# Turning and copying a pair's score maxima earlier in a place, in a two-layer gated attention and expert kernel

## The chip, the cores and the metric

The kernel runs on one core of one Trainium2 chip. The metric is the device time of one execution in microseconds (us), the median of several runs. The engines are TensorE (PE in the profile, PEld for its weight loads), VectorE (DVE), ScalarE (ACT), GpSimd (POOL) and SyncE (SP, which here only issues DMAs).

## The reference, cut to what matters

The input x has 128 sequences of 128 tokens of 256 features; a context of the same shape gives keys and values.

```python
x = x + tanh(g_xattn[0]) * attention0(layernorm(x), ctx, ctx, mask0)        # 16 heads of 16, softmax over 128 keys
x = x + tanh(g_ffn[0])   * ffn0(layernorm(x))                               # 8 experts of width 64, the best one per token
x = x + tanh(g_xattn[1]) * attention1(layernorm(x) @ q_w, ctx @ k_w, ctx @ v_w, mask1)
x = x + tanh(g_ffn[1])   * (shared_swiglu(layernorm(x)) + top2_of_8_experts(layernorm(x)))
```

Both attentions are a softmax with its row maximum subtracted: `probs = exp(scores - max(scores)) / sum`, `att = probs @ v`.

## The kernel before

**Groups, turns, places, units.** Four sequences make a group (32 groups). Five programs, one per engine, run the same skeleton: `turns` runs `run_turn(i, ...)` for i = -2 to 32, those from 1 to 29 as a hardware loop. A turn has 32 *places* (`for p in range(SLOTS)`). In a full turn places 0 to 15 hold the 16 *units* of attention 0 of group i+1 and places 16 to 31 the 16 units of attention 1 of group i; a unit is four heads of one sequence. Between the steps of the units each place carries a hand-written share of other work: projections, layer norms, turning of activations, the first feed-forward layer, the shared part and the dispatch of the second.

**One unit's way through the engines.** A unit p is in work over seven places:

- place p: PE `scores` (L780, behind a mask product L775 in attention 0) into the one bank `SQ`; it waits for `max_done` of the unit before, since the bank is single. DVE `maxima` (L1397) reduces it to four negated maxima a row in `negmax`.
- once per two units: PE `turn_maxima` (L788) turns the eight maxima of a pair into `maxT`, 8 rows of 128; DVE `copy_maxima` (L1402) copies them into `mT`.
- place p+3 (`ST_LAG`): PE `scores_turned` (L800 mask product in attention 0, L804 four products that add the maxima from `mT`, L807 the scores with keys on the rows) into one of two banks `ST`. It waits for `mt_ready` of its pair and for `exp_done` of the unit two before.
- place p+4: ACT `exponentials` (L1137, L1139). Place p+5: POOL `low_probabilities` (L640).
- place p+6 (`AV_LAG`): PE `values` (L825, twelve narrow products a unit) into `O`, which is in the bank `OB`. The four units of a sequence fill `O`; then DVE `divide` (L1380, L1384, L1385) reads it one place later and raises `o_read`. The first unit of the next sequence waits for `o_read` before it writes.

`maxT` is a strip of that same bank `OB`, so PE must not write it while DVE reads `O`, and `values` must not write `O` while DVE copies `maxT`. In the kernel before this needed no wait of its own: `turn_maxima` for the pair (p-2, p-1) was PE's last step of each even place p, behind `values`, and `scores` of place p+1 did not touch the bank. DVE's `copy_maxima` was likewise the last step of its even place. The pair is first used one place later: `scores_turned` in place p+1 (the unit p-2) waits for it.

**Order inside a place.** Each engine works strictly in the order of its program. PE in place p: `scores(p)`, `scores_turned(p-3)`, the place's other work, `values(p-6)`, and, p even, `turn_maxima(p-1)`. DVE in place p: `divide` (in places 2, 6, 10, ... 30), `maxima(p)`, the place's other work, and, p even, `copy_maxima`. The other work of DVE that the prediction names: `ffn0_split` (L1416, L1418: two instructions for each of four blocks, in places 1 and 2), the low parts of keys, queries and context (L1337), `gate_rows` (L1486 to L1494 in place 20), `swiglu_product` (L1425, L1429). On PE: `ffn0_second` (L913, L916) in places 3 and 4, `shared_first` (L835), `shared_second` (L941), `turn` (L753), `turn_context` (L760, places 19 and 21). On POOL: `dispatch` (L661, eight indirect DMAs in places 17 to 24), `shared_low` (L653), `add_attention` (L648), and `inverse_std` (L625 to L632) in place 24, which ACT's `normalise` (L1153) and PE's `turn` in place 25 wait for.

SP's queue stacks the queries of attention 1 in place 12 to 15 (L482) for the scores of place 16.

After the turns the routed experts run tile by tile (L1055 to L1082), and the outputs are gathered and added; the change does not touch that part.

Of the kernel before, what the change touches and what calls it, by code (L numbers as in the profile page):

```python
# [17 lines left out]
SEQS = 4  # L18
# [6 lines left out]
HT0 = 4  # L25
# [74 lines left out]
def build(nc, a, out):  # L100
# [12 lines left out]
    with ExitStack() as ctx:  # L113
# [621 lines left out]
        def _(pe):  # L735
# [45 lines left out]
                                       start=(l == 1 and t == 0 and e == 0), stop=True, skip_group_check=True)  # L781
                mm.then_inc(s_ready[l].by(u), 1)

            def turn_maxima(l, g, u):

                k = u // 2
                pe.wait_ge(max_done[l].sem, max_done[l].at(g, u))
                pe.transpose(maxT, negmax[:, k % 2, :], idb[:, :]).then_inc(t_ready[l].by(k), 1)  # L788

            def scores_turned(l, g, v, two_before):  # L790
                s, j = divmod(v, 4)
                tok = slice(s * P, (s + 1) * P)
                bank = ST[v % 2]
                k = v // 2
                pe.wait_ge(mt_ready[l].sem, mt_ready[l].at(g, k))
                if two_before:
                    l_, g_, v_ = two_before
                    pe.wait_ge(exp_done[l_].sem, exp_done[l_].at(g_, (v_, 1)))
                if l == 0:
                    pe.matmul(ps[:, bank, :].rearrange("p (n q) -> p n q", n=4), maskb[:, s, :],  # L800
                              idb[:, :].unsqueeze(1).to_broadcast([P, 4, P]), start=True, stop=False,
                              skip_group_check=True)
                for c in range(4):
                    pe.matmul(by_heads(bank)[:, c // 2, c % 2, :], pick[:, 4 * (v % 2) + c, :], mT[:, k % 2, :],  # L804
                              start=(l == 1 and c == 0), stop=False, skip_group_check=True)
                for t in range(KT):
                    mm = pe.matmul(by_heads(bank)[:, t, :, :], KS[l][:, j, t, tok], QS[l][:, j, :, t, tok],  # L807
                                   start=False, stop=True, skip_group_check=True)
                mm.then_inc(st_ready[l].by(v), 1)

            def values(l, g, v, seq_before):
                s, j = divmod(v, 4)
                if v == 0:
                    vn, c = ("v0", 0) if l == 0 else ("v1", 1)
                    pe.wait_ge(lo[vn].sem, lo[vn].at(g, c))
                pe.wait_ge(plo_done[l].sem, plo_done[l].at(g, v))
                if j == 0 and seq_before:
                    l_, g_, s_ = seq_before
                    pe.wait_ge(o_read[l_].sem, o_read[l_].at(g_, s_))
                for t in range(KT):  # L820
                    for e in range(2):
                        c = t * 2 + e
                        h = 8 * t + 2 * j + e
                        for n, (pp, pv) in enumerate(PARTS):
                            mm = pe.matmul(O[:, h, :], (PH, PL)[pp][:, v % 4, c * P:(c + 1) * P],  # L825
                                           V[l][pv][:, s * HEADS + h, :],
                                           start=(j == 0 and c == 0 and n == 0), stop=(n == 2),
                                           skip_group_check=True)
                mm.then_inc(av_done[l].by(v), 1)
# [76 lines left out]
                          tokT[:, :], start=False, stop=True, skip_group_check=True).then_inc(e_g1.by(n), 1)  # L906

            def ffn0_second(g, n):
                pe.wait_ge(e_lo.sem, e_lo.at(g, n))
                for s in range(SEQS):  # L910
                    tok = slice(s * P, (s + 1) * P)
                    if n == 0:
                        pe.matmul(y(s, F[0]), tokT[:, tok], b2[:, :], start=(s % 2 == 0), stop=False,  # L913
                                  skip_group_check=True)
                    for m, (ph_, pw) in enumerate(PARTS):
                        mm = pe.matmul(y(s, F[0]), (HH, HL)[ph_][:, n, tok], w(pw, "W2", n, 0, D),  # L916
                                       start=False, stop=(n == HT0 - 1 and m == 2), skip_group_check=True)
                    if n == HT0 - 1 and s % 2:
                        mm.then_inc(e_sums.by(s // 2), 1)
# [26 lines left out]
            def run_turn(i, l0, l1, pre, f1):  # L946
                def at(p):
                    return unit(i, p, l0, l1, f1)

                for p in range(SLOTS):  # L950
                    if at(p):
                        scores(*at(p), at(p - 1))
                    if at(p - ST_LAG):
                        scores_turned(*at(p - ST_LAG), at(p - ST_LAG - 2))
                    if l1:
                        if p in (1, 2):

                            pe.wait_ge(e_act.sem, e_act.at(i, p))
                            keys(i, p - 1)
                        if p in (3, 4):  # L960
                            ffn0_second(i, 2 * p - 6)
                            ffn0_second(i, 2 * p - 5)
                        if p in (5, 6):
                            pe.wait_ge(lo["k"].sem, lo["k"].at(i, p - 5))
                            kept_values(i, p - 5)
                        if p == 7:
                            pe.wait_ge(resid["b"].sem, resid["b"].at(i, SEQS - 1))
                            count_keys(i)
                        if p == 8:
                            pe.wait_ge(lo["v1"].sem, lo["v1"].at(i, 1))  # L970
                            turn(i, "c", xn, (T, T + 1))
                        if p == 10:
                            queries(i, 0)
                            queries(i, 1)
# [57 lines left out]
                            push_others(3)  # L1032
                    if at(p - AV_LAG):
                        l, g, v = at(p - AV_LAG)
                        if v >= 4:
                            values(l, g, v, (l, g, v // 4 - 1))
                        elif l == 0:
                            values(l, g, v, (1, i - 1, SEQS - 1) if f1 else None)
                        elif p < AV_LAG:
                            values(l, g, v, (l, g, v // 4 - 1) if v >= 4 else None)  # L1040
                        else:
                            values(l, g, v, (0, i + 1, SEQS - 1) if l0 else None)
                    if p % 2 == 0 and at(p - 1):
                        turn_maxima(*at(p - 1))

            turns(run_turn, pe.Fori)

# [229 lines left out]
        def _(dve):  # L1277
# [238 lines left out]
            def run_turn(i, l0, l1, pre, f1):  # L1516
# [7 lines left out]
                for p in range(SLOTS):  # L1524
# [6 lines left out]
                        divide(1, i, (p - 26) // 4, link_c)  # L1531
                    if at(p):
                        maxima(*at(p))
                    if f1 and p in (3, 7):
                        measure_one(1, i - 1, 2 + (p - 3) // 4, link_d)
                    if l0 and p in (11, 15, 19, 23):
# [77 lines left out]
                    if l0:  # L1614
                        if p == 26:
                            turned_low(i + 1, "b", XT, (T, T + 1))
                        if p == 28:
                            top1_rows(i + 1, link_b)
                    if p % 2 == 0 and at(p - 1):
                        l, g, u = at(p - 1)  # L1620
                        copy_maxima(l, g, u // 2)

            turns(run_turn, dve.Fori)

# [132 lines left out]
```

## Time and profile before

| | |
|---|---|
| median of 3 runs | 4636.92 us (4634.05 to 4638.38) |
| the profiled execution, its own time | 4634.45 us |
| its span, first to last instruction | 4632.7 us |
| mean granted TensorE clock over the span | 0.909 |
| PE, DVE, ACT, POOL busy, share of the span | 76%, 62%, 52%, 57% |

A row of instructions gives its line, engine, operation, output and inputs, and behind the bar what ended the idle time just before it. In the lists by time the first column is the start in us from the span's start, the second the duration, and a bracket the idle time before it and its releaser. A full turn is shown by the one that begins at 1265.4 us and ends at 1378.1 us (112.7 us); the other full turns of the loop look like it.

### The profile page before, as it was taken

What the parts mean: (1) busy time and instruction counts of PE and PEld (TensorE: products, weight loads), DVE (VectorE), ACT (ScalarE), POOL (GpSimd) and SP (SyncE); (2) the same over time, 40 slices, a digit from 0 to 9 for tenths busy, and PEclk for the clock granted to TensorE, in tenths of its full rate; (3) what the DMA queues carried; (4) which work ended last, traced back from release to release, by engine and by line L of the source; (5) the groups of instructions that cost most, each with busy time, mean ns of one, the idle gap of its engine ahead of it and who ended that gap; (6) DMA issues with size and microseconds to landing.
All of it is one profiled execution on the core that took longest, in us unless ns stands there. A gap on an engine that the chain in (4) does not pass through costs nothing. (4 is left out here: it accounts for less than half of the span.)

```text
span 4632.7 us, 116039 instructions
## 1 busy us (share of the span) xinstructions
PE 3528.1 (76%) x40080; PEld 2669.0 (58%) x40081; DVE 2893.5 (62%) x8100; ACT 2413.2 (52%) x4287; POOL 2650.1 (57%) x3097
## 2 busy tenths in 40 slices
PE   1888888888888888888888888888888749999000
PEld 0566666666666666666666666666666537777000
DVE  2666666666666666666666666666666555555333
ACT  1666555656555555555666656555565425555000
POOL 3456555555555555555555555555555555554776
PEclk9999999999999999999999999999999879999555
DMA  4333333333323333333233323333332134444666
GB/s 157 84 89 82 87 88 87 82 82 82 82 82 82 87 88 84 82 82 82 82 82 82 82 82 82 84 86 87 87 83 71 46 119 147 145 148 141 194 201 192
DMA packets 291134, 462.13 MB, mean 100 GB/s; under 512 B 39974, under 2 KB 164668, under 8 KB 289596
## 3 DMA queue, kind: packets, MB, share of 16 engines
q1 hardware_dynamic: 252220, 350.18, 27.1%
q0 software_dynamic: 38400, 104.91, 7.7%
q8 instruction: 346, 5.67, 0.5%
q14 instruction: 168, 1.38, 0.1%
HBM read 257.82 MB, written 178.26 MB: 94 GB/s over the span
## 5 line engine op out<-in xcount | busy, mean ns | idle before, releaser
L640 POOL TENSOR_TENSOR prob<-prob 128x512 f16<-128x512 f32 x1024 | 1199.6, 1182 | 301.2 <-ACT prob L1139 297.6
L1397 DVE TENSOR_REDUCE negmax<-ps 128x4 bf16<-128x512 f32 x1024 | 699.1, 683 | 459.8 <-PE ps L780 444.9
L1137 ACT ACTIVATE prob<-ps,lnP 128x512 f32<-128x512 f32 x1024 | 701.4, 685 | 404.8 <-PE ps L807 403.7
L1139 ACT ACTIVATE prob<-ps,lnP 128x512 f16<-128x512 f32 x1024 | 705.2, 689 | 0.0
L804 PE MATMUL ps<-mT,pick 128*128 128x128 bf16 x4096 | 421.9, 229 | 129.8 <-DVE mT L1402 120.9
L825 PE MATMUL ps<-V_h,prob 128*128 128x17 f16 x8192 | 468.4, 172 | 24.2 <-DVE att L1385 17.8
L825 PEld LDWEIGHTS ps<-V_h,prob 128*128 128x128 f16 x8192 | 423.1, 97 | 87.8 <-issue 46.2
L804 PEld LDWEIGHTS ps<-mT,pick 128*128 128x128 bf16 x4096 | 303.6, 103 | 232.5 <-issue 138.6
L780 PE MATMUL ps<-key_stack,query_stack 128*128 128x128 f16 x4096 | 416.7, 227 | 9.9 <-DMA query_stack<-queries_laid_out 5.2
L807 PE MATMUL ps<-query_stack,key_stack 128*128 128x256 f16 x2048 | 414.4, 286 | 0.0
L825 PE MATMUL ps<-V_l,prob 128*128 128x17 f16 x4096 | 408.9, 171 | 0.0
L648 POOL TENSOR_TENSOR x_after_c<-att,x_after_b 128x256 f32<-128x256 f32 x128 | 93.0, 726 | 540.7 <-DVE att L1385 540.7
L716 POOL DMA_INDIRECT x_after_a<-slot_rows,ridx x272 | 257.5, 947 | 225.7 <-PE ps L1055 179.0
L800 PE MATMUL ps<-idb,mask_bias 128*128 128x512 bf16 x512 | 201.7, 394 | 213.6 <-DVE mT L1402 194.2
L825 PEld LDWEIGHTS ps<-V_l,prob 128*128 128x128 f16 x4096 | 338.1, 97 | 25.6
L653 POOL TENSOR_TENSOR hid<-hid 128x256 f16<-128x256 f32 x256 | 172.2, 673 | 307.1 <-ACT hid L1173 304.3
L780 PEld LDWEIGHTS ps<-key_stack,query_stack 128*128 128x128 f16 x4096 | 286.4, 100 | 95.4 <-issue 16.3
L1173 ACT ACTIVATE hid<-hid 128x256 f16<-128x256 f32 x256 | 106.7, 417 | 385.1 <-DVE hid L1429 385.1
L753 PE MATMUL ps<-id,xn 128*128 128x128 f32 x768 | 171.5, 328 | 177.7 <-ACT xn L1153 173.7
L728 POOL DMA_INDIRECT key_stack<-ydram,yidx x256 | 247.4, 966 | 101.1 <-issue 84.6
L835 PE MATMUL ps<-XD_h,WH 128*128 128x256 f16 x1024 | 283.5, 277 | 2.2 <-DVE hid L1429 2.1
L661 POOL DMA_INDIRECT slot_rows<-xd,slot_i x256 | 257.9, 1007 | 46.8 <-issue 44.5
(281 smaller groups left out, 9525.1 us busy)
## 6 DMA issues: line engine op xcount, KB each, us to landing
query_stack<-queries_laid_out SPq DMA_DIRECT2D x384, 128.0 KB, 4.0
key_stack<-keys_laid_out SPq DMA_DIRECT2D x192, 256.0 KB, 3.8
ydram<-x_ln SPq DMA_DIRECT2D x136, 256.0 KB, 2.1
x_ln<-in_x SPq DMA_DIRECT2D x32, 512.0 KB, 3.8
ctx_in<-in_ctx SPq DMA_DIRECT2D x32, 512.0 KB, 3.8
queries_laid_out<-Q_h SPq DMA_DIRECT2D x64, 256.0 KB, 2.5
queries_laid_out<-Q_l SPq DMA_DIRECT2D x64, 256.0 KB, 2.7
x_in<-in_x SPq DMA_DIRECT2D x32, 512.0 KB, 5.5
```

Of the source, the lines that this page charges most:

```text
L640: pool.tensor_tensor(PL[:, v % 4, :], P32[:, v % 4, :], PH[:, v % 4, :], ALU.subtract)\
L661: pool.indirect_dma_start(slot_rows[:, :], bass.IndirectOffsetOnAxis(slot_i[:, c:c + 1], 0), xd[:, s, :].bitcast(I32), None).then_inc(scat ...
L716: pool.indirect_dma_start(r_in[i % 2][:, h_, :].bitcast(I32), None, slot_rows[:, :], bass.IndirectOffsetOnAxis(ridx[:, h_, i:i + 1], 0))\
L728: pool.indirect_dma_start(c_y[i % 2][:, c, :], None, ydram[:, :], bass.IndirectOffsetOnAxis(yidx[:, n:n + 1], 0))\
L780: mm = pe.matmul(by_heads(SQ)[:, t, e, :], QS[l][:, j, e, t, tok], KS[l][:, j, t, tok], start=(l == 1 and t == 0 and e == 0), stop=True, s ...
L804: pe.matmul(by_heads(bank)[:, c // 2, c % 2, :], pick[:, 4 * (v % 2) + c, :], mT[:, k % 2, :], start=(l == 1 and c == 0), stop=False, skip ...
L807: mm = pe.matmul(by_heads(bank)[:, t, :, :], KS[l][:, j, t, tok], QS[l][:, j, :, t, tok], start=False, stop=True, skip_group_check=True)
L825: mm = pe.matmul(O[:, h, :], (PH, PL)[pp][:, v % 4, c * P:(c + 1) * P], V[l][pv][:, s * HEADS + h, :], start=(j == 0 and c == 0 and n == 0 ...
L835: mm = pe.matmul(out_, w(pw, name, k, m * P, P), src[px][:, k, tok], start=(start and n == 0), stop=(stop and bias is None and n == 3 * KT ...
L1137: act.activation(P32[:, v % 4, :], src, ACT.Exp, bias=lnP[:, :], scale=scale)\
L1139: act.activation(PH[:, v % 4, :], src, ACT.Exp, bias=lnP[:, :], scale=scale)\
L1397: dve.tensor_reduce(negmax[:, k % 2, 4 * r:4 * r + 4], ps[:, SQ, :].rearrange("p (c k) -> p c k", c=4), AX, ALU.max, negate=True).then_inc ...
```

## The change

On PE `turn_maxima` moves from the end of an even place to right behind `scores_turned`, ahead of the other work and of `values`. Since `values` of the place before may just have completed a sequence, `turn_maxima` then waits for `o_read` of that sequence (`whole_before`: it applies in places 2, 6, 10, ... 30). And since `values` now comes behind the turning, in each even place it waits for `mt_ready` of the pair. On DVE `copy_maxima` moves from the end of the even place to right behind `maxima`. `ffn0_second` gets an explicit wait for the last GELU of the layer (`e_act` of block 3) ahead of its first block. No instruction that computes is added, removed or resized; no DMA is touched.

```diff
--- before.py
+++ after.py
@@ -781,10 +781,13 @@
                                        start=(l == 1 and t == 0 and e == 0), stop=True, skip_group_check=True)
                 mm.then_inc(s_ready[l].by(u), 1)
 
-            def turn_maxima(l, g, u):
+            def turn_maxima(l, g, u, whole):
 
                 k = u // 2
                 pe.wait_ge(max_done[l].sem, max_done[l].at(g, u))
+                if whole:
+                    l_, g_, s_ = whole
+                    pe.wait_ge(o_read[l_].sem, o_read[l_].at(g_, s_))
                 pe.transpose(maxT, negmax[:, k % 2, :], idb[:, :]).then_inc(t_ready[l].by(k), 1)
 
             def scores_turned(l, g, v, two_before):
@@ -808,8 +811,11 @@
                                    start=False, stop=True, skip_group_check=True)
                 mm.then_inc(st_ready[l].by(v), 1)
 
-            def values(l, g, v, seq_before):
+            def values(l, g, v, seq_before, maxima_turned):
                 s, j = divmod(v, 4)
+                if maxima_turned:
+                    l_, g_, u_ = maxima_turned
+                    pe.wait_ge(mt_ready[l_].sem, mt_ready[l_].at(g_, u_ // 2))
                 if v == 0:
                     vn, c = ("v0", 0) if l == 0 else ("v1", 1)
                     pe.wait_ge(lo[vn].sem, lo[vn].at(g, c))
@@ -906,6 +912,8 @@
                           tokT[:, :], start=False, stop=True, skip_group_check=True).then_inc(e_g1.by(n), 1)
 
             def ffn0_second(g, n):
+                if n == 0:
+                    pe.wait_ge(e_act.sem, e_act.at(g, HT0 - 1))
                 pe.wait_ge(e_lo.sem, e_lo.at(g, n))
                 for s in range(SEQS):
                     tok = slice(s * P, (s + 1) * P)
@@ -947,11 +955,18 @@
                 def at(p):
                     return unit(i, p, l0, l1, f1)
 
+                def whole_before(p):
+
+                    done = at(p - AV_LAG)
+                    return (done[0], done[1], done[2] // 4) if done and done[2] % 4 == 3 else None
+
                 for p in range(SLOTS):
                     if at(p):
                         scores(*at(p), at(p - 1))
                     if at(p - ST_LAG):
                         scores_turned(*at(p - ST_LAG), at(p - ST_LAG - 2))
+                    if p % 2 == 0 and at(p - 1):
+                        turn_maxima(*at(p - 1), whole_before(p - 1))
                     if l1:
                         if p in (1, 2):
 
@@ -1032,16 +1047,13 @@
                             push_others(3)
                     if at(p - AV_LAG):
                         l, g, v = at(p - AV_LAG)
+                        turned_here = at(p - 1) if p % 2 == 0 else None
                         if v >= 4:
-                            values(l, g, v, (l, g, v // 4 - 1))
+                            values(l, g, v, (l, g, v // 4 - 1), turned_here)
                         elif l == 0:
-                            values(l, g, v, (1, i - 1, SEQS - 1) if f1 else None)
-                        elif p < AV_LAG:
-                            values(l, g, v, (l, g, v // 4 - 1) if v >= 4 else None)
+                            values(l, g, v, (1, i - 1, SEQS - 1) if f1 else None, turned_here)
                         else:
-                            values(l, g, v, (0, i + 1, SEQS - 1) if l0 else None)
-                    if p % 2 == 0 and at(p - 1):
-                        turn_maxima(*at(p - 1))
+                            values(l, g, v, (0, i + 1, SEQS - 1) if l0 else None, turned_here)
 
             turns(run_turn, pe.Fori)
 
@@ -1531,6 +1543,9 @@
                         divide(1, i, (p - 26) // 4, link_c)
                     if at(p):
                         maxima(*at(p))
+                    if p % 2 == 0 and at(p - 1):
+                        l, g, u = at(p - 1)
+                        copy_maxima(l, g, u // 2)
                     if f1 and p in (3, 7):
                         measure_one(1, i - 1, 2 + (p - 3) // 4, link_d)
                     if l0 and p in (11, 15, 19, 23):
@@ -1616,9 +1631,6 @@
                             turned_low(i + 1, "b", XT, (T, T + 1))
                         if p == 28:
                             top1_rows(i + 1, link_b)
-                    if p % 2 == 0 and at(p - 1):
-                        l, g, u = at(p - 1)
-                        copy_maxima(l, g, u // 2)
 
             turns(run_turn, dve.Fori)
```

## Rows read from the trace of the kernel before

**Rows 1.** Who waited for whom, whole span (total us, times, longest).

```profile
PE ps L800 <- DVE mT L1402: 194.2, 122, 4.1
...
PE ps L804 <- DVE mT L1402: 120.9, 108, 3.6
```

**Rows 2.** Who waited for whom, PE, the turn 1265.4 to 1378.1.

```profile
PE ps L800 <- DVE mT L1402: 6.3, 4, 3.9
PE ps L804 <- DVE mT L1402: 3.8, 3, 2.6
PE ps L753 <- ACT xn L1153: 3.3, 3, 2.9
```

**Rows 3.** Stretch, us, busy PE, PEld, DVE, ACT, POOL; then PE clock, DMA, GB/s.

```profile
1265.40:1378.10 112.70, 95.51 (x1133) 71.93 (x1133) 76.97 (x229) 66.98 (x122) 65.38 (x79) 0.94 0.30 84
1332.20:1355.00 22.80, 17.21 (x239) 14.94 (x236) 15.81 (x43) 11.50 (x24) 18.94 (x24) 0.98 0.50 149
```

**Rows 4.** PE by time, places 2 and 3.

```profile
1272.04 0.38 PE L835 MATMUL ps<-CT_kept_h,WH 128*128 128x512 f16 x1
...
1274.51 0.39 PE L780 MATMUL ps<-key_stack,query_stack 128*128 128x128 f16 x4
1278.75 0.39 PE L800 MATMUL ps<-idb,mask_bias 128*128 128x512 bf16 x1 [3.85 <-DVE mT L1402]
...
1279.84 0.42 PE L916 MATMUL ps<-WH,hid 128*128 128x256 f16 x1
1280.05 0.42 PE L916 MATMUL ps<-WL,hid 128*128 128x256 f16 x1
...
1283.92 0.27 PE L916 MATMUL ps<-WL,hid 128*128 128x256 f16 x1
1284.03 0.27 PE L916 MATMUL ps<-WH,hid 128*128 128x256 f16 x1
```

**Rows 5.** DVE by time, places 2 and 3.

```profile
1271.97 0.42 DVE L1385 TENSOR_TENSOR att<-ps,rden 128x256 f32<-128x256 f32 x1
1272.31 0.68 DVE L1397 TENSOR_REDUCE negmax<-ps 128x4 bf16<-128x512 f32 x1
...
1278.42 0.20 DVE L1402 COPY mT<-ps 8x128 bf16<-8x128 bf16 x1
1278.55 0.67 DVE L1397 TENSOR_REDUCE negmax<-ps 128x4 bf16<-128x512 f32 x1
```

**Rows 6.** DVE by time, places 20 and 21.

```profile
1337.92 0.69 DVE L1397 TENSOR_REDUCE negmax<-ps 128x4 bf16<-128x512 f32 x1 [2.56 <-PE ps L780]
...
1341.44 0.68 DVE L1337 SCALAR_TENSOR_TENSOR CT_l<-ps,CT_h 128x512 f16<-128x512 f32 x1
1342.04 0.20 DVE L1402 COPY mT<-ps 8x128 bf16<-8x128 bf16 x1
```

**Rows 7.** PE by time, places 30 and 31.

```profile
1372.10 0.22 PE L788 MATMUL ps<-idb,negmax 128*8 128x128 bf16 x1
1372.25 0.40 PE L780 MATMUL ps<-key_stack,query_stack 128*128 128x128 f16 x4
1372.69 0.40 PE L804 MATMUL ps<-mT,pick 128*128 128x128 bf16 x4
```

**Rows 8.** POOL by time, places 21 to 25.

```profile
1342.06 0.66 POOL L653 TENSOR_TENSOR hid<-hid 128x256 f16<-128x256 f32 x1 [1.58 <-ACT hid L1173]
...
1345.87 0.72 POOL L648 TENSOR_TENSOR x_after_a<-att,x_in 128x256 f32<-128x256 f32 x1 [0.89 <-DVE att L1385]
...
1354.76 0.20 POOL L632 TENSOR_TENSOR shift<-c_zero,ptmp 128x4 f32<-128x4 f32 x1
```

**Rows 9.** SP queue by time, places 12 to 15.

```profile
1316.05 2.66 SPq L482 DMA_DIRECT2D query_stack<-queries_laid_out  x6
```

**Rows 10.** PE by time, place 16.

```profile
1323.91 0.38 PE L780 MATMUL ps<-key_stack,query_stack 128*128 128x128 f16 x4
```

**Rows 11.** L1418 over the span, duration ns min/median/max.

```profile
L1418 DVE SCALAR_TENSOR_TENSOR hid<-hid x128: 691/693/1528, 169.4 to 3639.8; 128x512 f16<-128x512 f32 x128
```

## The prediction, as put on record before the changed kernel ran

> **What bounds the kernel now.** The span is 4632.7 us, of which the turns fill some 3,600; only they are touched. The chain that ended last shows only the stages behind the turns, so I read the list of waits first, then one turn by time. The reader is to see in the waits of the whole span that PE's two largest are one thing: `scores_turned` waits for `mT`, 194.2 us at its mask product and 120.9 at L804, 315.1 us together [rows 1]. In the shown turn they are 6.3 + 3.8 = 10.1 us in seven places [rows 2]; 315.1 / 10.1 = 31, so the shown turn stands for all. In it PE is busy 95.5 of 112.7 us, DVE 77.0, POOL 65.4 [rows 3]: outside of its waits PE is the bound, and the others have room on average, though not in every place.
>
> The lists by time say why `mT` is late. In place 3 the four score products end their issue at about 1274.51 + 0.22 = 1274.73, and L800 starts at 1278.75 [rows 4]. The pair's maxima were whole on DVE at 1272.31 + 0.68 = 1272.99, but the copy stood behind the last step of place 2 and ran at 1278.42 [rows 5]: two feed-forward blocks (L1416, L1418) and a low part came first. Places 20 and 21 are alike: maxima whole at 1337.92 + 0.69, copy at 1342.04, PE 2.6 us late [rows 6, 2]. The maxima are never the late part; the copy's place in DVE's program is.
>
> **The change: gains.** I walk a full turn in order, shift each step by what PE has gained before it, and note where another signal becomes the last.
>
> Place 3: L800 follows the scores at once, which saves 1278.75 - 1274.73 = 4.0 us. The idle time also cost clock: behind it the products of L916 start 0.21 us apart (1279.84, 1280.05), later 0.11 (1283.92, 1284.03) [rows 4]: the granted clock was at its lower level, 1.2 GHz. About thirteen products ran so; 13 x 0.105 = 1.4 us come back. Less 0.1, as DVE's next maxima end late: **+5.3 us**.
>
> Place 21: the copy now precedes `gate_rows`, `swiglu_product` and the low context (L1337, done at 1342.12 [rows 6]); but PE's `turn_context` in the same place needs that low context and stands some 1.3 us for it. Of 2.8 us **+1.5 us** stay.
>
> The five other waits of the turn are 10.1 - 3.85 - 2.63 = 3.6 us (places 7, 13, 17, 19, 29; the two subtracted are the longest of rows 2). In places 23, 27 and 31 there is a smaller one, the bare round trip: turning at 1372.10, L804 at 1372.69, 0.59 us, of which the turning takes 0.15 and the score products 0.22 [rows 7]: 0.2 us each. At 29 0.3 us remains, where PE then stands for `tokens`. A mask product held back with the wait adds 0.2 at three places. Together 3.6 + 0.6 - 0.3 + 0.6 = **+4.5 us**.
>
> Gains: 5.3 + 1.5 + 4.5 = 11.3 us a turn.
>
> **Costs.** (a) The wait for `o_read` now stands ahead of the turning and the place's other work. Place 2 is the pattern: PE's other work starts at 1272.04, so it could turn then [rows 4]; `att` is whole at 1271.97 + 0.42 = 1272.39, plus 0.06 for the signal [rows 5]: 0.4 us. In attention 0's places the mask products (0.22 us each) cover more of the divide than in attention 1's, if DVE has no backlog. By the same comparison, with DVE's backlog moved up by PE's gain: place 6 0.5 us, 14 0.55, 18 0.1, 22 0.7 (behind the outputs added in place 21). In place 30 `values` waits for the same signal already, and 10 and 26 are covered. Sum 2.3 us.
>
> (b) The round trip now lies between turning and `values`. Other work in between (at least six products at 0.11 us) hides it; places 0 and 30 have none: 0.59 - 0.15 = 0.44 us each [rows 7]. In places 4 and 24 DVE reaches `maxima`, and so the copy, late: 0.3 us each. Sum 1.5 us.
>
> (c) Chains that do not pass through `mT`. The third and fourth layer norms go DVE, POOL, ACT, PE in places 6 to 9: 0.5 us of the gain is lost there. In place 25 PE stands 2.9 us at L753 [rows 2] for ACT's rows, and these for POOL's step at 1354.76 [rows 8]. POOL is busy 18.94 of the 22.8 us before [rows 3] and idle before two steps only, 1.58 and 0.89 us [rows 8]; so what is gained from place 18 on can't exceed some 2 us by place 25, and my walk has 1.8. Cost 0.1. Sum 0.6 us.
>
> (d) DVE's copy waits for PE at the head of the place, with everything of DVE queued behind it, `maxima` of the next unit first, and PE's scores wait for those. In place 2 the maxima end at 1272.99 [rows 5]; the turning, moved behind `att`, would start at 1272.45 and be there for DVE at 1272.7. DVE does not wait: 0. The other bound is the slow rival.
>
> (e) SP: the queries of attention 1 leave in issues from 1316.05 to 1318.71 [rows 9]; with about 4 us to landing (an estimate from such issues in the page) they are there at 1322.7, and place 16 starts at 1323.91 [rows 10]. Between their writing and place 16 PE gains 1.2 us (place 13) and loses 0.55 (14): it just holds, 0; at worst 0.5 us.
>
> (f) The new wait in `ffn0_second` is for a GELU that ends before place 1: 0.
>
> Costs: 2.3 + 1.5 + 0.6 = 4.4 us. **Net 6.9 us a turn.** The waits count for 31 turns, but the outer ones lack the other work that hides (b), so I take 30.5: 210 us. The profiled execution's own 4634.5 us becomes 4424; the median lies 2.5 us above that execution, so the forecast is **4426 us**.
>
> One rule was weighed. L1418, both inputs in SBUF, takes 0.69 us at the median and up to 1.53 [rows 11]; the long ones lie in places 2 and 3, where POOL computes `prob` beside it. The Trainium skill (SBUF — State Buffer, "Who interferes with whom") has a vector instruction with two SBUF inputs and a GpSimd one that reads SBUF exclude each other for their whole length; the trace agrees in size. A shorter turn presses the two together. Four more such meetings a turn, at 1.53 - 0.69 = 0.84 us, would take 3.4 us if all fell on a backlog: 4426 + 30.5 x 3.4 = 4530 us, against 4426 without.
>
> **The rivals.** *Half goes to new waits.* If DVE's backlog is longer than in my walk and each of the seven `o_read` waits outside place 30 costs 0.5 us more, 3.5 go: 4637 - 30.5 x 3.4 = 4533 us (4480 to 4610). For it: DVE's busy stretches (places 1 to 3, 12 to 13, 20 to 21) are each followed by such a place. Against: DVE is idle a third of the turn [rows 3].
>
> *All stays.* DVE works off its backlog behind PE's steps and POOL's chain shrinks: 4637 - 30.5 x 11.3 = 4292 us (4230 to 4370). Against: POOL's queue before place 25 [rows 3].
>
> *No change*: the waits reappear at `scores` for `max_done`, since DVE's maxima stand behind the same work as the copy did. Against: in place 3 the next maxima stand 0.13 us behind the copy [rows 5], but PE has 3.1 us of feed-forward products to do meanwhile. 4637 us.
>
> *Slower*: DVE is parked. Its copy waits for PE's turning, which stands behind `scores_turned`, which may wait for ACT. From 6.9 / 16 = 0.43 us of DVE idle in each of the 16 even places, in a turn that DVE then paces, the gain is gone; at 0.6 us it is 2.7 us a turn, 4637 + 82 = 4719 us. Against: the 0.3 us of cover in (d).
>
> **How the numbers follow.** Forecast 0.70 (4370 to 4480: ten small terms, each off by 0.2 us or so, 1.5 us a turn together, are 45 us). Half 0.13, all 0.09, no change 0.03, slower 0.05. For 8 in 10 the range takes the forecast's and a part of the half and whole cases: 4360 to 4505 us. 0.2% is 9 us, about what a measurement of this kernel can tell from no change: faster 0.92, same 0.03, slower 0.05.
>
> **What would show it.** L800 and L804 no longer wait for `mT`, and place 3's slow products are gone; the turning L788 waits for `att` for 2 to 3 us a turn; `values` waits for the copy for 1 to 1.5; `turn_context` stands in place 21 for the low context; L753 still waits some 3 us in place 25; a full turn lasts 105.8 us. The forecast is wrong if L788 waits for `att` for over 5 us a turn, if DVE's copy sits idle for the turning for over 0.4 us on average, or if place 16 waits for its queries.

## The result, and the profile after

| | before | after |
|---|---|---|
| median | 4635.49 us (4 runs, 4632.42 to 4638.38) | 4423.08 us (4 runs, 4420.78 to 4425.08) |
| ratio, 95% interval | 1 | 0.954 [0.9526, 0.9555] |
| span of the profiled execution | 4632.7 us | 4422.6 us |
| PE, DVE, ACT, POOL busy, share of the span after | | 79%, 65%, 54%, 60% |

The forecast was 4426 us (4360 to 4505). A table of places shows where the 212 us came from. Each place is measured from the start of its first PE product to that of the next place's first, as the mean over turns 2 to 28 (27 of them).

| place | before | after | difference, us |
|---|---|---|---|
| 3 | 10.40 | 4.58 | -5.82 |
| 21 | 5.95 | 4.52 | -1.43 |
| 7, 13, 17, 19, 29 | 18.10 | 14.17 | -3.93 |
| 23, 27, 31 | 11.08 | 10.45 | -0.63 |
| 2, 6, 14, 18, 22 (`att` waits) | 15.05 | 17.05 | +2.00 |
| 0, 1, 30 | 7.19 | 8.39 | +1.20 |
| 8, 9 (norm chain), 25 | 12.80 | 13.60 | +0.80 |
| the other 11 | 32.34 | 33.04 | +0.70 |
| whole turn | 112.89 | 105.81 | -7.08 |

The two profiled executions stand 4634.5 - 4424.3 = 210.2 us apart, which is 7.08 us times 29.7 turns.

The list of waits of the changed kernel (whole span; total us, times, longest) has no row for `scores_turned` on `mT` any more. The two rows of [rows 1] are gone, 315.1 us. These stand in their place:

```profile
PE ps L753 <- ACT xn L1165: 179.0, 106, 68.8
...
PE ps L791 <- DVE att L1397: 48.0, 139, 1.8
...
PE ps L760 <- DVE CT_l L1349: 45.6, 29, 2.0
...
PE ps L831 <- DVE mT L1414: 30.8, 79, 1.0
...
PE ps L807 <- ACT prob L1151: 11.9, 41, 1.5
```

L791 is the turning (L788 before), L760 `turn_context`, L831 `values`, L807 the pick products of `scores_turned` (L804 before); on DVE, L1409 is the maxima and L1414 the copy. L753 cost 173.7 us before, so it hardly moved. The other three large rows are 124.4 us. Not all of that is new: before, `values` waited for the same `att` signal, 15.2 us of the 17.8 us of this row in place 30:

```profile
PE ps L825 <- DVE att L1385: 17.8, 36, 1.1
```

After, that row is 1.0 us. So some 107 us of PE's 315 us of waiting came back, most of it as waits that the list of costs had named.

The shown turn (1205.9 to 1312.3) in the view by stretches answers to the first row of [rows 3], and in the stretch of the same turn up to place 3 the mean granted clock is 0.83 (0.84 before, in 1265.4 to 1275.9), taken up under "Not foreseen" below:

```profile
1205.90:1312.30 106.40, 95.99 (x1134) 69.49 (x1135) 76.48 (x229) 66.78 (x122) 65.57 (x79) 0.94 0.33 89
1205.90:1216.00 10.10, 9.48 (x87) 5.18 (x88) 6.90 (x14) 5.01 (x8) 3.12 (x4) 0.83 0.01 2
```

PE's busy time is the same as before (95.99 against 95.51 us), and so is the mean granted clock of the turn (0.94 in both): in sum the gain is idle time that is gone. The slow products that left place 3 came back elsewhere, in places 1, 21 and 22.

PE by time in place 3 of this turn answers to [rows 4]. L803 and L807 now follow the scores after 0.22 us, where 4 us of nothing stood, and the products behind them run 0.11 us apart from the first on:

```profile
1215.99 0.39 PE L780 MATMUL ps<-key_stack,query_stack 128*128 128x128 f16 x4
1216.21 0.38 PE L803 MATMUL ps<-idb,mask_bias 128*128 128x512 bf16 x1
1216.43 0.39 PE L807 MATMUL ps<-mT,pick 128*128 128x128 bf16 x4
1216.65 0.38 PE L810 MATMUL ps<-query_stack,key_stack 128*128 128x256 f16 x2
1216.87 0.27 PE L921 MATMUL ps<-b,tokT 128*128 128x256 f16 x1
1216.98 0.27 PE L924 MATMUL ps<-WH,hid 128*128 128x256 f16 x1
```

DVE by time, place 2, answers to [rows 5]. The copy runs directly behind the maxima, ahead of the feed-forward blocks L1428 and L1430, and DVE did not stand for it:

```profile
1213.11 0.42 DVE L1397 TENSOR_TENSOR att<-ps,rden 128x256 f32<-128x256 f32 x1
1213.45 0.68 DVE L1409 TENSOR_REDUCE negmax<-ps 128x4 bf16<-128x512 f32 x1
1214.05 0.20 DVE L1414 COPY mT<-ps 8x128 bf16<-8x128 bf16 x1
1214.18 0.44 DVE L1428 TENSOR_SCALAR hid<-hid 128x512 f16<-128x512 f32 x1
1214.66 1.53 DVE L1430 SCALAR_TENSOR_TENSOR hid<-hid 128x512 f16<-128x512 f32 x1
```

Places 21 and 22 by time show what took the place of the wait of [rows 6]. PE stands 1.57 us in `turn_context` for the low context, then 0.38 us for `att`, and the products behind run 0.21 us apart, PE's lower clock level:

```profile
1277.34 0.66 PE L760 MATMUL ps<-id,ctx_in 128*128 128x128 f32 x4 [1.57 <-DVE CT_l L1349]
...
1279.34 0.22 PE L791 MATMUL ps<-idb,negmax 128*8 128x128 bf16 x1 [0.38 <-DVE att L1397]
...
1279.68 0.42 PE L841 MATMUL ps<-XD_l,WH 128*128 128x256 f16 x1
1279.89 0.42 PE L841 MATMUL ps<-XD_h,WL 128*128 128x256 f16 x1
```

### The profile page after: what moved, and what is told of

It is laid out like the page before. It is cut to its first block and busy times, and to the rows that moved or that the text cites. A ratio compares the mean times of both kernels' runs of the same rounds, so it can differ in the third digit from the quotient of the medians.

```text
span 4422.6 us, 116490 instructions
## 1 busy us (share of the span) xinstructions
PE 3498.2 (79%) x40080; PEld 2573.5 (58%) x40081; DVE 2871.9 (65%) x8100; ACT 2399.8 (54%) x4287; POOL 2656.4 (60%) x3097
## 3 DMA queue, kind: packets, MB, share of 16 engines
q14 instruction: 168, 1.38, 0.1%
## 5 line engine op out<-in xcount | busy, mean ns | idle before, releaser
L1409 DVE TENSOR_REDUCE negmax<-ps 128x4 bf16<-128x512 f32 x1024 | 700.4, 684 | 617.8 <-PE ps L780 613.5
L831 PE MATMUL ps<-V_h,prob 128*128 128x17 f16 x8192 | 468.9, 172 | 38.9 <-DVE mT L1414 30.8
L831 PEld LDWEIGHTS ps<-V_h,prob 128*128 128x128 f16 x8192 | 418.2, 97 | 108.8 <-issue 37.6
L807 PE MATMUL ps<-mT,pick 128*128 128x128 bf16 x4096 | 413.6, 226 | 13.1 <-ACT prob L1151 11.9
L831 PE MATMUL ps<-V_l,prob 128*128 128x17 f16 x4096 | 409.1, 171 | 0.0
L807 PEld LDWEIGHTS ps<-mT,pick 128*128 128x128 bf16 x4096 | 303.7, 101 | 84.5 <-ACT prob L1151 19.6
L831 PEld LDWEIGHTS ps<-V_l,prob 128*128 128x128 f16 x4096 | 337.9, 97 | 23.6 <-issue 0.3
L753 PE MATMUL ps<-id,xn 128*128 128x128 f32 x768 | 178.4, 335 | 186.9 <-ACT xn L1165 179.0
L841 PE MATMUL ps<-XD_h,WH 128*128 128x256 f16 x1024 | 290.2, 283 | 2.2 <-DVE hid L1441 2.1
L841 PE MATMUL ps<-XD_l,WH 128*128 128x256 f16 x1024 | 289.5, 283 | 0.0
L841 PE MATMUL ps<-XD_h,WL 128*128 128x256 f16 x1024 | 289.4, 283 | 0.0
```

The costliest lines, as they stand in the source:

```text
L841: mm = pe.matmul(out_, w(pw, name, k, m * P, P), src[px][:, k, tok], start=(start and n == 0), stop=(stop and bias is None and n == 3 * KT ...
L1409: dve.tensor_reduce(negmax[:, k % 2, 4 * r:4 * r + 4], ps[:, SQ, :].rearrange("p (c k) -> p c k", c=4), AX, ALU.max, negate=True).then_inc ...
```

## The experiments

Twelve kernels were run, each timed against the kernel before on the same chip; lengths of places are again means over turns 2 to 28. In this list the "order" of a place means both halves of the change there: turning and copy early, or both where they were. A helper (`early_pe(p)`, `early_dve(p)`) chooses.

| kernel | median us | ratio to before, 95% interval |
|---|---|---|
| e1: place 2 alone early | 4525.26 | 0.9762 [0.9746, 0.9779] |
| e2: all early but 2 and 20 | 4661.74 | 1.005 [1.0034, 1.0066] |
| e3: only DVE's copy early | 4644.27 | 1.0019 [1.0009, 1.003] |
| e4: only PE's turning early | 4788.04 | 1.0322 [1.0305, 1.034] |
| e12: all early but 0 and 30 | 4403.23 | 0.9512 [0.9497, 0.9526] |
| e5: after, gate rows later | 4378.67 | 0.9447 [0.9431, 0.9463] |
| e8: e2, gate rows later | 4532.02 | 0.9775 [0.9759, 0.9791] |
| e6: after, POOL's queue spread | 4365.25 | 0.9419 [0.9403, 0.9436] |
| e7: e5 and e6 | 4340.06 | 0.9367 [0.9351, 0.9383] |
| e9: e6 spread wider, gates in 31 | 4324.58 | 0.9326 [0.9311, 0.9342] |
| e10: e9, old order in 0 and 30 | 4290.02 | 0.9249 [0.9234, 0.9265] |
| e11: e9, old order everywhere | 4551.36 | 0.9814 [0.9798, 0.9831] |

**One place alone, and all but two (e1, e2).**

```diff
+def early_pe(p):                        # early_dve(p) is the same
+    return p == 2                       # e2: p not in (2, 20)
...
-                    if p % 2 == 0 and at(p - 1):
+                    if p % 2 == 0 and at(p - 1) and early_pe(p):
                         turn_maxima(*at(p - 1), whole_before(p - 1))
```

> Only in place 2 are turning and copy early; all other even places keep the order of the kernel before. Theory (terms carried by places): place 3 alone gives 5.3 us a turn, less 0.4 for the wait for att in place 2 and 0.5 for the layer-norm chain in places 6 to 9, so 4.4 us x 30.5 = 134 us off 4637: about 4503 us (4480 to 4530); place 3 lasts about 4.6 us instead of 10.4, places 13, 17 and 21 keep their waits for mT. Rival (another chain, POOL's or the DMAs', paces the turn, and the gain came from the sum of many places): at most half of that, over 4570 us.

> The complement in the large: places 2 and 20 keep the old order, the fourteen other even places have the new one. Theory: the 4.5 us of the small waits, less about 1.3 us for att and 1.3 us for the round trip ahead of values, so some 2 to 2.5 us a turn: about 4565 us (4545 to 4590). Places 3 and 21 stay at 10.4 and about 5.5 us. Rival (spread gain): under 4500 us.

e1 gives 110 us, inside its range; e2 loses 26, where a gain of some 70 was expected. They make 84 us together, where the whole change gives 212. Place 20 is early in neither, so this sum alone does not show that places fail to add up; the lengths of places do. The turn is 3.43 us shorter in e1, 0.91 longer in e2 and 7.08 shorter with all places early: 4.6 us are missing from the sum, and place 21 accounts for them (+1.27 in e1, +2.18 in e2, -1.43 with all). What place 20 alone would give was not run.

In e1 place 3 is 4.58 us long, the same as after, so its full gain is there; but place 21 grew from 5.95 to 7.22. There PE's wait is as long as before (3.0 us from the scores to the pick products in 26 of 27 turns, in both kernels), but the products behind it run 0.17 to 0.21 us apart on average in all 27 turns. In the kernel before they run 0.11 us apart in 17 turns and 0.13 or more in ten. Against those 17 turns twelve products at 0.10 us more are 1.2 us; place 5 grew too, by 0.5, which was not followed up. PE by time, e1, place 21 of the shown turn (L817 is the pick product, L851 the `wide` product):

```profile
1306.31 0.40 PE L790 MATMUL ps<-key_stack,query_stack 128*128 128x128 f16 x4
1309.33 0.60 PE L817 MATMUL ps<-mT,pick 128*128 128x128 bf16 x4 [2.63 <-DVE mT L1426]
...
1310.37 0.42 PE L851 MATMUL ps<-XD_l,WH 128*128 128x256 f16 x1
1310.58 0.42 PE L851 MATMUL ps<-XD_h,WL 128*128 128x256 f16 x1
```

In e2 place 21 is 8.13 us long: the wait itself is 3.9 us from scores to pick, and the slow products come on top; the kernel's mean granted clock is 0.891 against 0.909. PE by time, e2, place 21:

```profile
1351.54 0.40 PE L790 MATMUL ps<-key_stack,query_stack 128*128 128x128 f16 x4
1355.47 0.60 PE L817 MATMUL ps<-mT,pick 128*128 128x128 bf16 x4 [3.53 <-DVE mT L1426]
```

The 0.9 us more than in the kernel before come from one instruction on DVE. The first step of `gate_rows`, an operation on 128x4 values, stands in front of the copy there. These are its rows over the span of before, e2 and after (lines L1486, L1510, L1498; ns min/median/max):

```profile
L1486 DVE TENSOR_SCALAR den<-den x32: 158/847/862, 325.2 to 3744.4; 128x4 f32<-128x4 f32 x32
```

```profile
L1510 DVE TENSOR_SCALAR den<-den x32: 159/1736/1756, 327.1 to 3772.4; 128x4 f32<-128x4 f32 x32
```

```profile
L1498 DVE TENSOR_SCALAR den<-den x32: 147/1612/1631, 321.3 to 3533.4; 128x4 f32<-128x4 f32 x32
```

It takes 0.15 us at least and 1.76 us at most. DVE and POOL by time beside each other, before, then e2:

```profile
1338.53 0.84 DVE L1486 TENSOR_SCALAR den<-den 128x4 f32<-128x4 f32 x1
...
1337.14 0.99 POOL L661 DMA_INDIRECT slot_rows<-xd,slot_i  x1 [0.17 <-issue]
1338.16 1.17 POOL L640 TENSOR_TENSOR prob<-prob 128x512 f16<-128x512 f32 x1
```

```profile
1350.72 1.74 DVE L1510 TENSOR_SCALAR den<-den 128x4 f32<-128x4 f32 x1
...
1350.26 0.99 POOL L671 DMA_INDIRECT slot_rows<-xd,slot_i  x1 [0.17 <-issue]
1351.27 1.16 POOL L650 TENSOR_TENSOR prob<-prob 128x512 f16<-128x512 f32 x1
```

In both the small operation ends with POOL's `prob` (1338.53 + 0.84 = 1339.37 against 1338.16 + 1.17 = 1339.33; 1352.46 against 1352.43). Over the span it ends 34 to 38 ns behind that step in all long cases (27 of 32 before, e1 and after, 28 of 32 in e2), whatever its own start. What differs is the start: 0.36 us into `prob` before, 0.42 us ahead of it after, 0.54 us ahead of it in e2, while the indirect DMA issue still runs. The earlier DVE arrives, the longer it stands.

**Gate rows away from there (e5, e8).** Part 3 of `gate_rows` and `keep_gates` move to place 25.

```diff
-                        if p == 20:
+                        if p == 25:
                             gate_rows(i - 1, 3, link_d)
-                        if p == 24:
                             keep_gates(i - 1, link_d)
```

> The changed kernel with gate_rows part 3 and keep_gates moved on DVE from places 20 and 24 to place 25, where DVE has nothing to do. Theory: this chain of seven small instructions, whose first (L1498) took 1.61 us here beside POOL's prob and 0.84 before, is what holds the low context and so turn_context in place 21 (1.7 us) and, over the slower clock behind it, place 22. These go, but POOL's chain into place 25 gives only some 1 to 1.5 us back: 4423 - 30.5 x 1.2 = 4386 us (4370 to 4405); place 21 lasts under 3.1 us instead of 4.5. Rival (the low context waits for ACT, not for DVE's queue): no change, 4423 us.

> The kernel of e2_all_but_two (old order in places 2 and 20) with the gate rows moved as in e5. e2 came out 26 us above the kernel before instead of 70 below; its place 21 lasts 8.1 us. Theory: L1510 stands 1.74 us beside POOL's operations, and the longer wait behind it drops the clock; with the chain gone from place 20, place 21 falls to about 4.5 us and the small gains show: about 4555 us (4530 to 4580). Rival (early turning in the other fourteen places is itself a loss): still over 4630 us.

After the move place 21 is 2.72 us long instead of 4.52 and the kernel 44 us faster. On e2 the same move takes 130 us back (4661.74 to 4532.02; place 21 from 8.13 to 3.39). So e2's loss was the chain through `gate_rows` and the clock behind it, and not the fourteen other places: without place 21 e2's turn is 1.3 us shorter than before, still less than the 2 to 2.5 us expected. Both expectations held for e5; e8 came out 23 us below its 4555 and its place 21 1.1 us below the 4.5. The kernel before with the gate rows moved alone was not run, so what the move is worth without any early turning is not shown. In e5 the first step's median is 0.418 us.

**One half alone (e3, e4).**

```diff
+def early_pe(p):
+    return False        # e4: True
+def early_dve(p):
+    return True         # e4: False
```

> DVE's copy right behind its maxima, PE's turning still last in the place. DVE then stands with all its work until PE has ended each even place. Theory: the 4.0 us of idle time and the 1.4 us of slow clock in place 3 still go, as the copy no longer stands behind the feed-forward blocks, but DVE is parked 1 to 1.5 us in busy even places and its low parts come later; about 3.5 us a turn gained, 4530 us (4470 to 4590). Rival (DVE parked is the bound): 4637 us or more.

> PE's turning right behind the turned scores, DVE's copy still last in its place; values waits for the copy. Theory: the copy's place in DVE's program is what made mT late, so nothing is gained, and the wait moves from scores_turned of the next place to values of this one, where the score products no longer cover it: 0.5 to 0.75 us more in each of about seven places: slower, about 4770 us (4690 to 4850). Rival (the turning was late): faster than 4600 us.

e3 is no faster than before, 114 us above its expectation. Place 3 falls to 6.29 us, 4.1 us less, but places 7, 8, 9, 25, 27 and 29 together are 4.95 us longer: DVE now stands for PE's late turning, and the maxima behind the copy come late. Waits of e3 (whole span):

```profile
DVE mT L1426 <- PE ps L801: 639.8, 480, 3.9
...
PE ps L785 <- DVE negmax L1421: 110.1, 68, 1.9
```

The first row was 257.2 us before and is 11.9 us after. This is the mechanism of the slow rival; its price here is the whole gain of place 3. e4 is 3% slower, inside its range: `values` waits for a copy that stands at the end of DVE's place.

```profile
PE ps L841 <- DVE mT L1426: 455.1, 345, 4.6
```

So neither half does the work: the gain needs both.

**The bare round trip (e12).** The order of before in places 0 and 30 alone, where nothing lies between turning and `values`.

```diff
+def early_pe(p):
+    return p not in (0, 30)
```

> The changed kernel with the order of before in places 0 and 30 alone (those are the two places where nothing lies between the turning and values). By the prediction's term (b) this takes 0.44 us back in each, 30.5 x 0.88 = 27 us: 4396 us. By the trace of the changed kernel place 30 is 0.42 us longer than before and place 0 is not: 30.5 x 0.42 = 13 us, 4410 us. The rival: what place 0 and 30 give back, places 1 and 31 take, since their mask products then wait for the later copy: 4423 us, no change.

Place 0 falls from 2.03 to 1.59 us and place 30 from 2.26 to 1.85: 0.44 and 0.41 us, the 0.44 each of the prediction. Place 31 takes 0.13 back. The whole turn is 0.79 us shorter (105.02), about 23 us by 29.7 turns; the medians are 20 us apart, the ratios 0.0028 or 13 us, with intervals that touch. So the rival (no change) fails by the places, and the time confirms it only weakly: 13 to 20 us lie between the two figures of the expectation that were worked out, 13 and 27.

**POOL's queue before place 25 (e6, e7).** `DISPATCH_AT` spreads the eight indirect issues, and `inverse_std` goes ahead of `shared_low` in place 24; e7 adds e5's move.

```diff
-                    if f1 and 17 <= p < 17 + 2 * SEQS:
+                    if f1 and p in DISPATCH_AT:      # (17, 18, 19, 20, 25, 26, 27, 28)
```

> The changed kernel with POOL freed ahead of place 25: four of the eight dispatch DMAs go from places 21 to 24 to places 25 to 28, and the second layer norm's inverse_std goes ahead of shared_low in place 24. Theory (POOL's queue sets L753 in place 25, 3.0 us of wait and 1.45 us of slow products): most of the wait and the slow clock go, 2.5 to 3.5 us a turn: about 4332 us (4310 to 4355). Rival (the norm's input, not POOL's queue, is late): under 1 us a turn, over 4395 us.

> e5 and e6 together. Theory: the two limit each other, so the sum is more than the two single gains: 4.5 to 5.5 us a turn, about 4270 us (4240 to 4300). Rival (each works alone): 4423 less the sum of both.

Place 25 falls from 6.71 to 3.44 us, which shows that POOL's queue held it; which of the two edits did it, the spread issues or the earlier `inverse_std`, was not separated. But place 29 grows from 2.63 to 4.34 and 27 from 3.05 to 3.61 us, so the turn gains 1.7 us of the 3.3, and the kernel 58 us: e6 stayed 33 us above its 4332. In place 29 PE now waits for DVE's `tokens`:

```profile
PE ps L904 <- DVE tokens L1477: 50.5, 30, 1.7
```

`tokens` is late since a small step ahead of it, a type conversion of 128x32 values, stands beside the issue and the `prob` that POOL now has there. It takes 1.89 to 1.91 us in 29 of the 32 groups, each time ending some 50 ns behind `prob`, where it took 0.18 in all of the changed kernel's. The rows of that step over the span, after and e6:

```profile
L1463 DVE CAST topf<-topi x64: 180/181/183, 163.1 to 3523.0; 128x32 f32<-128x32 uint32 x64
```

```profile
L1464 DVE CAST topf<-topi x64: 180/182/1911, 161.3 to 3465.7; 128x32 f32<-128x32 uint32 x64
```

So the wait of `gate_rows` has come back at another small operation. e7 missed by 70 us: the gate rows in place 25 now delay the divide, and place 26 is 4.72 us long. Waits of e7, where L792 is the turning and L904 the products of `tokens`:

```profile
PE ps L792 <- DVE att L1398: 109.6, 129, 2.8
...
PE ps L904 <- DVE tokens L1477: 27.4, 25, 1.7
```

This is the cost (a), 48.0 us after, grown to 109.6 by a backlog on DVE of the kind that the half rival feared.

**The version that came out fastest (e9, e10, e11).** Gate rows in place 31, `DISPATCH_AT = (17, 18, 19, 20, 26, 28, 29, 30)`, the wait for the scattered rows in 31; e10 takes the old order in places 0 and 30 too, e11 everywhere.

> As e7, but the gate rows go to place 31, where DVE waits for the next turn, instead of place 25, where they held the divide of place 26 (4.7 us instead of 2.9); the later four dispatches go to places 26, 28, 29 and 30, and POOL's wait for them to place 31. Theory: places 26, 27 and 29 fall back to 2.5, 3.0 and 2.6 us, 3 to 4 us a turn less than e7: about 4235 us (4215 to 4270). Rival (POOL and the next turn's start take it back): above 4300 us.

> As e9, with the old order of turning and copy in places 0 and 30, which have no other work to hide the round trip. Theory (cost b of the prediction): 0.44 us comes back in each, 0.2 us is lost in place 31 and nothing in place 1: 0.5 us a turn, 15 us under e9. Rival (the round trip there lies beside other waits): within 5 us of e9.

> As e9, but with the order of the kernel before for turning and copy in all places (waits for mT as before). It prices the change once POOL's chain and the gate rows no longer limit it. Theory: the change is worth place 3 (5.8 us), 13 (1.2), 17 (0.9), 7 (0.7), 19 and 29 (0.5 each), 21 (0.7), less 3 us for att and the round trip: 7.5 to 8 us a turn, so 4235 + 235 = 4470 us (4440 to 4500). Rival (the terms limit each other as e1 and e2 suggest): under 5 us a turn, below 4390 us.

e9 missed its expectation by 90 us and lies where its rival was put, above 4300 us: with the gate rows at the end of the turn DVE comes late into place 0, which grows to 3.23 us, and `values` waits. e10, without that wait on the path, is 35 us faster, where 15 were expected. Waits of e9, then of e10:

```profile
PE ps L832 <- DVE mT L1415: 72.1, 79, 4.2
```

```profile
PE ps L842 <- DVE mT L1427: 6.3, 15, 1.0
...
PE ps L786 <- DVE negmax L1422: 33.5, 32, 3.1
```

e10, at 4290.02 us, beats the changed kernel by 133 us. e11 measures the change itself on the rearranged kernel: 4551.36 to 4324.58, 227 us, and 110.14 to 102.32 us a turn, 7.8 where the theory said 7.5 to 8; its absolute time was off as e9's was, 51 us above its range.

## Why the prediction was right, step by step

- **Place 3, +5.3 us.** Measured 5.82. The idle time and the slow products are both gone. Right; 0.5 us too small. The sum had thirteen slow products of the feed-forward layer; the two score products ahead of them (L807) were slow too, 0.43 us instead of 0.22 together, which is 0.2 of it.
- **Place 21, +1.5 us** with `turn_context` standing 1.3 us for the low context. Measured 1.43, with 1.57 us in the shown turn and 45.6 us over 29 turns. The place was right. The 1.43 holds a loss that the walk had not: the gate step grew from 0.85 to 1.61 us. e5 shows the worth of the chain through the gate rows: 1.8 us in this place.
- **The other seven waits and the small ones, +4.5 us.** Places 7, 13, 17, 19, 29 gave 3.93, places 23, 27, 31 gave 0.63: 4.56. Right. Place 29 gave 0.54.
- **(a) the waits for `att`, 2.3 us.** Places 2, 6, 14, 18, 22 grew by 0.28, 0.06, 0.38, 0.21, 1.07: 2.0 us. The sum came out by luck. The waits themselves were priced at about twice what they are: by the rows of waits 48.0 + 1.0 - 17.8 = 31.2 us are new, 1.0 us a turn, and place 6 has none. What made up for it is place 22 (0.7 forecast), where PE is idle for only 0.4 us but the products ran at the lower clock level behind the wait of `turn_context`; with the gate rows moved (e5) place 22 is 3.39 us long, against 3.35 before. The wait at the turning reads 1.7 us in the shown turn and 48.0 / 31 = 1.5 on average as PE's idle time, under the 2 to 3 forecast.
- **(b) the round trip before `values`, 1.5 us.** e12 found 0.44 and 0.41 us for the 0.44 each in places 0 and 30. Places 4 and 24 grew by 0.04 and 0.12 us instead of 0.3 each: DVE was not as late there. `values` waits 30.8 / 31 = 1.0 us a turn, the lower end of what was forecast; 24.6 of the 30.8 lie in places 0 and 30.
- **(c) chains outside of `mT`, 0.6 us.** Places 8 and 9 grew by 0.36 and 0.23, place 25 by 0.21: 0.8. Right, and e6 shows the cause in place 25 by taking it away.
- **(d) DVE parked, 0.** Right: its wait for the turning fell from 257.2 to 11.9 us (rows of before and of after below). e3 shows that it is true only because the turning moved too.

```profile
DVE mT L1402 <- PE ps L788: 257.2, 277, 3.2
```

```profile
DVE mT L1414 <- PE ps L791: 11.9, 41, 2.2
```

- **(e) the queries' DMA, 0, at worst 0.5.** One of the three named signs of being wrong showed, though weakly: place 16's first products wait for the queries in 14 turns, 0.37 us each. In the row below the longest, 4.9, is behind the last full turn and was there before (5.2 us in all then). The wait stands ahead of the first product of place 16, so the table has it in place 15, which grew by 0.27 us. By the rows it is 0.2 us a turn, inside the "at worst". The shown turn's issues started at 1251.73 and took 2.85 us.

```profile
PE ps L780 <- DMA query_stack<-queries_laid_out: 10.0, 15, 4.9
```

```profile
1251.73 2.85 SPq L482 DMA_DIRECT2D query_stack<-queries_laid_out  x6
```

- **(f) the new wait in `ffn0_second`, 0.** Right: the list of waits after has no row for L921 or L924 on PE.
- **Not foreseen.** Place 1 grew by 0.8 us. In both kernels PE stands 2.44 us at the turn's start, and some 3 us of the products behind it run at its lower clock level. Before, that stretch lay in place 0 and the first products of place 1 (1265.68 to 1268.87); after, it lies wholly in place 1 (L841, 0.42 us apart, 1209.52 to 1210.80), while place 0 ran at the higher level but waits 0.39 us for the copy:

```profile
1207.54 0.18 PE L831 MATMUL ps<-V_h,prob 128*128 128x17 f16 x1 [0.39 <-DVE mT L1414]
...
1209.52 0.63 PE L841 MATMUL ps<-CT_kept_h,WH 128*128 128x512 f16 x1
1209.95 0.63 PE L841 MATMUL ps<-CT_kept_l,WH 128*128 128x512 f16 x1
...
1211.42 0.38 PE L841 MATMUL ps<-CT_kept_h,WL 128*128 128x512 f16 x1
```

e12 took the wait away and place 1 stayed at 4.00 us, so the wait is not what moves the slow stretch; what does is open. Much of the 0.8 is only moved: place 0 did not grow in spite of its round trip. Places 0 and 1 together grew by 0.78 us; less the 0.44 of the round trip, 0.34 us were not foreseen.

Net 7.08 us against 6.9 and 29.7 turns against 30.5: 210.2 us against 210. The mechanism was right: the waits for `mT` and their slow products are gone, and smaller waits of the named kinds came. That the time came out within 3 us is luck all the same: place 3 and place 1 missed by 0.5 and 0.8 us, the waits of (a) by 1.3, and they missed in both directions. Of the rivals, slower and no change are out: DVE stands for the turning for 11.9 us in all, and the scores wait for the maxima for 1.9. *Half* did not come, but e7 shows its mechanism when DVE has one more block ahead of the divide. *All stays* needed POOL's chain before place 25 to shrink. It doesn't by itself: place 25 went from 6.50 to 6.71 us, and only e6, which cuts the chain, brings it to 3.44. e10, where POOL's steps and the gate rows were moved by hand, reaches 4290 us, about that rival's 4292, by other means.

The rule that was weighed (extra meetings of L1418 and `prob`, 4530 us) did not decide by the instruction I had named. That step, L1430 after, has the same median, 694 ns against 693; 62 of its 128 last over 0.9 us in both kernels, and their sum went from 139.7 to 141.7 us, where four more meetings a turn would have added some 100. The maximum is 1672 ns against 1528. The same kind of exclusion showed instead at a small operation that the prediction did not price, below.

## What to carry to other kernels

When a value goes PE, DVE, PE, move both ends of the round trip: the early copy alone parked DVE (no gain), the early turning alone made the next reader wait (3% slower), together they gave 4.6%. Look for places where the new order has nothing between the turning and its reader, and keep the old order there (13 to 20 us here, 35 in the rearranged kernel). Don't add results of single places, and look at places far from the edit: place 21 grew by 1.3 us with place 2 alone early, through the lower clock level, and by 2.2 us with fourteen others early, since DVE, coming earlier, met POOL's work at another phase and the clock fell behind the longer wait.

## What the runs showed of the hardware

**A small DVE operation can stand for 1.7 to 1.9 us.** The 128x4 step ends 34 to 38 ns behind POOL's `prob` step in 27 or 28 of 32 cases in four kernels, and takes 0.85, 1.61 or 1.74 us by its start alone. It has one SBUF input, and so is not the kind weighed in the prediction. In e6 the conversion of 128x32 values stands for 1.9 us in the same way. It also stands through the indirect DMA issue of POOL that comes ahead of `prob`, whose end to the start of `prob` is some 30 ns: DVE does not get in between. The larger operation L1428 shows both orders in place 2 of the changed kernel. At 1214.18 it starts 0.12 us ahead of a `prob` and takes 0.44 us, and that `prob` takes 1.34 us where 1.16 is the median; at 1216.11 it starts 0.51 us into a `prob` that ends at 1217.20, and takes 1.38 us (row below). The Trainium skill (SBUF — State Buffer, "Who interferes with whom") says that `cast` and `tensor_scalar` can enter, when their operands meet its conditions, a mode that takes the port pair shared with GpSimd for the whole instruction, and that the other engine then fully blocks. The traces agree in kind: who comes second waits for the other's end. That it is this port and not another exclusion was not separated here.

```profile
1216.11 1.38 DVE L1428 TENSOR_SCALAR hid<-hid 128x512 f16<-128x512 f32 x1
```

**The same wait may or may not cost clock.** The 3.0 us from scores to pick products in place 21 was followed by products at the higher clock level in 17 of 27 turns of the kernel before and in none of 27 in e1, where place 3 had lost its idle time and nothing around place 21 was changed. Twelve products at 0.21 instead of 0.11 us make 1.2 us, nearly half of PE's idle time there, 2.6. So a gain in one place can be paid back a few places on; what of the work ahead decides it stays open.
